# Row maxima on their way into the scores: one transpose and two DMAs in place of eight transposes, with a lead of 44 steps

## The chip, the core and the metric

One core of one Trainium2 chip. The metric is the device time of one execution in microseconds; the profile adds where it goes. TensorE (PE) multiplies, VectorE (DVE), ScalarE (ACT) and GpSimd (POOL) work on elements, SyncE (SP) issues most of the DMAs.

## What is computed

Two layers over 2048 rows of 256 numbers. Layer 0 is a linear attention with running sums and a ternary gate. Layer 1 is what this change touches: causal softmax attention with 16 heads of 16 numbers and an ALiBi bias, and beside it a gate that is a mixture of 8 experts, two for each row:

```python
scores = einsum('bqhd,bkhd->bhqk', q, k) / sqrt(16)
scores = where(causal, scores + slopes * (k - q), NEG)
attn = softmax(scores, axis=-1)
out = einsum('bhqk,bkhd->bqhd', attn, v).reshape(b, s, d) @ out_w.T + out_b
x = x + out * silu(moe(layernorm(x)))
```

## The kernel before, in words

The softmax subtracts each row's maximum, and the kernel makes the scores twice. The first time, A, a tile has 128 queries on the partitions and up to 512 keys beside them (`score_a`, L1519), and VectorE takes the maximum of each row (`reduce_a`, L1243). The second time, B, a tile has 128 keys on the partitions and up to 512 queries beside them (`score_b`, L1543), ScalarE takes its exponential (`exponential`, L843), and TensorE multiplies that with the values (`values`, L1584). In the diagonal tiles masks are added (L1553, L1563). The maxima enter B as three more rows of an operand: the B operand has 54 rows of positions and parts of q or k and three rows with the negative maxima of the queries, in three bf16-sized parts; the other operand has the constant UNIT there.

Heads go in 8 pairs. A pair has four chunks of 512 queries with 8, 16, 24 and 32 tiles, 80 in all, so there are 640 tiles of A and as many of B. One loop over steps n, written out on every engine in the same order, does A tile n and B tile n - LEAD. TensorE scores two steps at a time, at even n. A has three banks once the loop is under way (four up to step WIDE), B has two.

What a chunk m of A needs once it is done: VectorE makes the 128 x 8 maxima (L1251), GpSimd splits them in three parts (`maxima`, L566 to L574), TensorE turns them (`turn_maxima`, L1594) in step TURN_AT, 4 steps after the chunk's end (16, 16, 8, 4 in the first pair): for each of 2 heads and 4 query tiles one transpose of 128 x 3 into partitions 64 to 66 of bank 7. ScalarE copies the 3 x 1024 numbers from there straight into the operand (`max_rows`, L824), a step later. `score_b` waits for that copy (`mt_copied`) at a chunk's first tile.

Bank 7 has three users: the turns; the head transposes (`heads_out`, L1602), LEAD + 12 steps after a chunk's end, whose sums VectorE takes (L1259); and the down projections of the experts (`down`, L1492), in DOWN_AT, whose result VectorE takes too (L1155). They go in the order of the list BANK7: by step, and within a step turn, heads, down. Before each, TensorE waits until the last user's data has been read, the turn's by L824.

The experts run beside the loop, in 23 blocks of 256 rows, one about every 22 steps: SyncE fetches weights and rows (L462 to L464), `up` (L1478), ScalarE (L809, L815), VectorE (L1136, L1145), GpSimd's splits, `down`. Their steps don't depend on LEAD. At the end of the loop the output projections (L1615 to L1627) stand among the last B tiles, in the steps of END_AT; the rest of them follow the loop.

Of the kernel before, what the change touches and what calls it, by code (L numbers as in the profile page):

```python
# [13 lines left out]
F32, F16, BF16, I32 = mybir.dt.float32, mybir.dt.float16, mybir.dt.bfloat16, mybir.dt.int32  # L14
ALU = mybir.AluOpType
ACT = mybir.ActivationFunctionType
AX = mybir.AxisListType

P = 128
# [4 lines left out]
CH = 512  # L24
NC = S // CH
TC = CH // P
# [10 lines left out]
HALF_ROWS = P // 2  # L37
ROWS = POS + 3 * HD
ROWS_A = slice(0, ROWS)
ROWS_B = slice(HALF_ROWS, HALF_ROWS + ROWS + 3)  # L40
ROWS_MAX = slice(HALF_ROWS, HALF_ROWS + 3)
ROWS8 = POS * H // 2
SCORE, UNIT = 16.0, 1024.0

# [6 lines left out]
TOTAL = PAIRS * PER_PAIR  # L51
QUADS = 4
RING = 8
LEAD = 40
LAG = 3
WIDE = 40
SLOTS = 256
BLOCKS = (2 * S + E * (SLOTS - 1)) // SLOTS
FIRST_BLOCK, EVERY = 76, 22
# [30 lines left out]
TURN_AT = {chunk_end(m) + ((16, 16, 8, 4)[m] if m < NC else 4): m for m in range(NC * PAIRS)}  # L90
HEADS_AT = {chunk_end(m) + LEAD + 12: m for m in range(NC * PAIRS)}
BLOCK_AT = {FIRST_BLOCK + EVERY * b // 4 * 4: b for b in range(BLOCKS)}
# [13 lines left out]
STORE_AT = {n + 1: b for n, b in DOWN_AT.items()}  # L106
STEPS = TOTAL + LEAD
END_PAIRS = [2 * c + r for c in ORDER for r in range(2)]

MARKED, GAP, PLACED, EXPERTS_KNOWN, SORTED = 3, 8, 21, 24, 28  # L110
END_AT = {646: 0, 651: 1, 657: 2, 661: 3, 671: 4, 675: 5}
ADD_AT = {TOTAL - 10 + 3 * n: t
          for n, t in enumerate([2 * q + r for q in END_PAIRS for r in range(2)])}
GATHERS = NT
GATHER_AT = {TOTAL - 40 + 3 * n: n for n in range(NT)}
VALUES_AT = {PER_PAIR * p + LEAD + LAG + 3: p for p in range(1, PAIRS - 1)}
BANK7 = sorted([(n, 0, m) for n, m in TURN_AT.items()] + [(n, 1, m) for n, m in HEADS_AT.items()]
# [3 lines left out]
def ds(start, size):  # L121
    return bass.ds(start, size)


def build(nc, x, w_qkv0, w_out0, w_ffn, b_ffn, w_qkv1, b_qk1, b_v1, w_out1, b_out1, slopes, pos_rows, pick,
          masks, ident, table, gate_w, gate_b, w1, b1, w2, b2, out):
    ctx = ExitStack()
    with ctx:
        def sb(name, shape, dt=F32):
            return ctx.enter_context(nc.sbuf_tensor(name, shape, dt))  # L130

        def sem(name):
            return ctx.enter_context(nc.semaphore(name))
# [9 lines left out]
        OPS = sb("OPS", [P, 4, 2, S], F16)  # L143
# [11 lines left out]
        MASK = sb("MASK", [P, 6, P], BF16)  # L155
# [20 lines left out]
        NM = sb("NM", [P, 2, 2, TC])  # L176
        NR = sb("NR", [P, 2, 2, 2, TC])
        NP = sb("NP", [P, 2, 2, 3, TC], BF16)
        UNITS = sb("UNITS", [3, P], F16)
        RC = sb("RC", [P, 2, TC, 2])  # L180
        HS = sb("HS", [P, 2, TC, 2, HD + 1])
# [82 lines left out]


        PS = [ctx.enter_context(nc.psum_tensor(f"bank{i}", [P, CH], F32)) for i in range(8)]
        MTP = PS[7][ROWS_MAX, :].bitcast(BF16).rearrange("r (j n) -> r j n", j=2)

        w_in0, cast_in, w_ffn_in, w_out_in, w_q1_in = (
            sem("w_in0"), sem("cast_in"), sem("w_ffn_in"), sem("w_out_in"), sem("w_q1_in"))  # L270
# [26 lines left out]
        row_max, max_part, mt_ps, mt_copied, b_scored = (  # L297
            sem("row_max"), sem("max_part"), sem("mt_ps"), sem("mt_copied"), sem("b_scored"))
# [28 lines left out]
        raw_in = [sem("raw_in0"), sem("raw_in1")]  # L327
        last_in = [sem("last_in0"), sem("last_in1")]
        second_in = sem("second_in")
        x_in = [sem(f"x_in{c}") for c in range(NC)]  # L330

        block = ctx.enter_context(nc.Block())
# [23 lines left out]
        def _(sp):  # L356
# [34 lines left out]

            def load_rows(h, half, done):

                base = (HALF_ROWS + 3) * half
                sp.dma_start(OPS[base:base + POS, h % 4, :, :],
                             all_rows[h // 8, POS * (h % 8):POS * (h % 8) + POS, :, :]).then_inc(done, 16)

            def load_parts(h, half, cols, done):

                base = (HALF_ROWS + 3) * half  # L400
                for side in range(2):
                    sp.dma_start(OPS[base + POS:base + ROWS, h % 4, side, cols],
                                 parts[side, :, HD * h:HD * h + HD, cols]).then_inc(done, 16)
# [19 lines left out]
            for c in range(NC):  # L423
# [4 lines left out]
                for m in range(4):  # L428
                    side, half = m // 2, m % 2
# [9 lines left out]
            for h in range(4):  # L439
                sp.dma_start(OPS[ROWS_MAX, h, 1, :].rearrange("j (q t) -> j q t", q=NT),  # L440
                             UNITS[:, :].unsqueeze(1).broadcast_to([3, NT, P])).then_inc(second_in, 16)
# [217 lines left out]
        def _(act):  # L659
# [152 lines left out]
            def gate_linear(b, f):  # L812

                half = slice(SLOTS * f, SLOTS * f + SLOTS)
                act.activation(GT[:, b % 2, half], PS[5][:, 0:SLOTS], ACT.Identity, scale=1 / 8,  # L815
                               bias=BB[:, b % 2, 0, f:f + 1]).then_inc(gate_read, 1)
# [3 lines left out]
            def max_rows(m):  # L820

                act.wait_ge(mt_ps, m + 1)
                p, a = m // NC, ORDER[m % NC]
                act.activation(OPS[ROWS_MAX, ds(2 * p % 4, 2), 0, CH * a:CH * a + CH], MTP, ACT.Copy,  # L824
                               scale=1 / UNIT).then_inc(mt_copied, 1)

            def chunk_out(m):

# [28 lines left out]
            for n in range(STEPS):  # L857
                if n >= LEAD:
                    exponential(n - LEAD)
                    ended = ends_of(n - LEAD - LAG - 2) if n - LEAD >= LAG + 2 else None  # L860
                    if ended is not None:
                        chunk_out(ended)
                if n - 1 in TURN_AT:
                    max_rows(TURN_AT[n - 1])
                if n in TANH_AT:
                    gate_tanh(*TANH_AT[n])
                if n in GATE_AT:
                    gate_linear(*GATE_AT[n])
                if n - 1 in END_AT:
                    end_out(END_AT[n - 1])  # L870
            chunk_out(NC * PAIRS - 1)
# [460 lines left out]
        def _(pe):  # L1332
# [71 lines left out]
            for k in range(KK):  # L1404
                for o in range(KK):
                    last = pe.transpose(PS[6 + k][:, P * o:P * o + P], QF[:, o, P * k:P * k + P], IDN[:, :])
# [122 lines left out]
            def score_b(tile):  # L1529

                p, c = place_b(tile)[:2]
                bank, slot, b, k, off = b_place(tile)
                if tile < 2:
                    pe.wait_ge(a_reduced, WIDE - 1 + tile)
                else:
                    pe.wait_ge(b_exped, tile - 1)
                if tile % PER_PAIR == 0:
                    wait(pe, opb_in, 16 * 2 * 3 * p)
                if tile % PER_PAIR == OFF[c]:
                    pe.wait_ge(mt_copied, NC * p + c + 1)  # L1540
                    if tile == 0:
                        pe.wait_ge(second_in, 16 * 4 + 16 * 2 * 3)
                last = mm(bank[:, off:CH], OPS[ROWS_B, slot, 1, P * k:P * k + P],  # L1543
                          OPS[ROWS_B, slot, 0, CH * b + off:CH * b + CH], start=True, stop=k < TC * b)
                if k < TC * b:
                    last.then_inc(b_scored, 1)
# [42 lines left out]
            def turn_maxima(m):  # L1589

                pe.wait_ge(max_part, 5 * m + 5)
                for j in range(2):
                    for q in range(TC):
                        last = pe.transpose(MTP[:, j, P * q:P * q + P], NP[:, m % 2, j, :, q], MASK[:, 2, :],  # L1594
                                            tile_position=(0, HALF_ROWS))
                last.then_inc(mt_ps, 1)

            def heads_out(m):

# [147 lines left out]
```

## Time and profile before

| | us |
|---|---|
| median of 3 runs (791.77 to 793.76) | 793.2 |
| the profiled execution | 793.2 |
| its span, first to last instruction | 791.4 |

Of the span TensorE is busy 85%, VectorE 76%, ScalarE 64%, GpSimd 35%. Layer 0 and the projections of layer 1 take the first 180 us, the A and B loop runs to 766 us, and the last output projections follow. A row of a group of instructions names the line, the engine, output and input with shapes, the count, then busy time and mean duration, and the idle time of the engine before them with what ended it. Matmuls are pipelined, so the records of two overlap.

### The profile page before, as it was taken

What the parts mean: (1) busy time and instruction counts of PE and PEld (TensorE: products, weight loads), DVE (VectorE), ACT (ScalarE), POOL (GpSimd) and SP (SyncE); (2) the same over time, 40 slices, a digit from 0 to 9 for tenths busy, and PEclk for the clock granted to TensorE, in tenths of its full rate; (3) what the DMA queues carried; (4) which work ended last, traced back from release to release, by engine and by line L of the source; (5) the groups of instructions that cost most, each with busy time, mean ns of one, the idle gap of its engine ahead of it and who ended that gap; (6) DMA issues with size and microseconds to landing.
All of it is one profiled execution on the core that took longest, in us unless ns stands there. A gap on an engine that the chain in (4) does not pass through costs nothing.

```text
span 791.4 us, 15209 instructions
## 1 busy us (share of the span) xinstructions
PE 671.1 (85%) x5530; PEld 321.1 (41%) x5530; DVE 601.2 (76%) x1222; ACT 505.1 (64%) x990; POOL 279.2 (35%) x458
## 2 busy tenths in 40 slices
PE   2478868877789999989998888989899899878875
PEld 1235545433234444444444434444444444323333
DVE  5999877579687888788788778878887797777431
ACT  2276694762377767666776677677677678666540
POOL 2314442006735333332333334243333333377111
PEclk9788889995699999999999999999999999999996
DMA  9720323525349433333566633232336540332101
GB/s 290 249 87 0 100 75 122 189 98 187 150 143 144 123 95 107 93 100 96 98 109 84 124 92 117 78 111 86 113 100 107 95 107 17 130 122 82 41 27 41
DMA packets 75894, 85.68 MB, mean 108 GB/s; under 512 B 33209, under 2 KB 59324, under 8 KB 75452
## 3 DMA queue, kind: packets, MB, share of 16 engines
q1 hardware_dynamic: 71114, 74.05, 35.6%
q0 software_dynamic: 3280, 8.98, 3.6%
q10 hardware_dynamic: 1426, 1.67, 0.7%
q8 instruction: 44, 0.72, 0.4%
q14 instruction: 30, 0.25, 0.1%
HBM read 39.54 MB, written 27.53 MB: 85 GB/s over the span
## 4 chain that ended last, share of the span: by engine, by line
PE 54%; ACT 16%; DVE 14%; issue 6%; DMA 5%; SPq 3%; POOL 1%; POOLq 0%; DVEq 0%; ACTq 0%
PE bank L1584 14%; PE bank L1519 10%; PE bank L1478 7%; ACT PR L843 5%; DVE PM L1243 5%; PE bank L1350 4%; PE bank L1492 4%; PE bank L1543 4%; ACT OPS L824 3%; PE bank L1393 2%; PE bank L1627 2%; DMA OPS<-qk_parts 2%; DMA qk_parts<-TG 2%; PE bank L1602 2%; ACT U L832 1%
## 5 line engine op out<-in xcount | busy, mean ns | idle before, releaser
L843 ACT ACTIVATE PR<-bank 128x512 f32<-128x512 f32 (+3 forms) x640 | 314.5, 534 | 170.2 <-PE bank L1543 95.7
L1243 DVE TENSOR_REDUCE PM<-bank 128x1 f32<-128x512 f32 (+3 forms) x640 | 357.4, 603 | 62.1 <-PE bank L1519 45.5
L1543 PE MATMUL bank<-OPS 57*128 57x512 f16 (+3 forms) x640 | 199.3, 355 | 21.1 <-ACT PR L843 16.7
L1519 PE MATMUL bank<-OPS 54*128 54x512 f16 (+3 forms) x640 | 191.1, 366 | 11.4 <-DVE PM L1243 7.8
L1584 PE MATMUL bank<-PR,VS 128*17 128x512 f32 (+3 forms) x1280 | 156.0, 539 | 0.0
L1519 PEld LDWEIGHTS bank<-OPS 54*128 54x128 f16 x640 | 46.1, 95 | 168.5 <-DVE PM L1243 130.3
L1478 PE MATMUL bank<-WB 128*128 128x256 f16 x552 | 76.7, 275 | 1.9 <-DVE YT L1145 1.9
L621 POOL CAST POSB<-YT 128x256 f16<-128x256 f32 x46 | 18.2, 396 | 168.5 <-DVE YT L1145 168.5
L1543 PEld LDWEIGHTS bank<-OPS 57*128 57x128 f16 x640 | 52.7, 93 | 59.8 <-ACT PR L843 52.0
L1553 PE MATMUL bank<-MASK 64*128 64x64 bf16 x512 | 58.8, 196 | 0.0
L1478 PEld LDWEIGHTS bank<-WB 128*128 128x128 f16 x552 | 48.4, 98 | 19.9 <-issue 10.2
L1563 PE MATMUL bank<-MASK 64*128 64x64 bf16 x512 | 52.9, 191 | 0.0
L1553 PEld LDWEIGHTS bank<-MASK 64*128 64x128 bf16 x512 | 43.6, 99 | 18.6 <-issue 3.0
L1563 PEld LDWEIGHTS bank<-MASK 64*128 64x128 bf16 x512 | 44.3, 97 | 7.5 <-issue 1.1
L566 POOL TENSOR_TENSOR NP<-NM,NIL 128x8 bf16<-128x8 f32 x32 | 6.4, 200 | 108.9 <-DVE NM L1251 108.9
L1492 PE MATMUL bank<-POSB 128*128 128x256 f16 x276 | 34.1, 273 | 12.1 <-ACT OPS L824 9.2
L1350 PE MATMUL bank<-XT,VV 128*128 128x512 f16 x144 | 35.7, 412 | 9.9 <-issue 8.4
L824 ACT ACTIVATE OPS<-bank 3x1024 f16<-3x1024 bf16 x32 | 32.4, 1014 | 18.2 <-PE bank L1594 17.0
L1393 PE MATMUL bank<-VV,YT 128*128 128x256 f32 x64 | 22.0, 518 | 19.4 <-DVE YT L1015 19.4
L587 POOL DMA_INDIRECT x_rows<-XT,SLOT x32 | 31.5, 985 | 17.4 <-issue 9.0
L598 POOL DMA_INDIRECT W<-y_rows,SLOT x32 | 31.2, 975 | 17.0 <-issue 8.8
L609 POOL TENSOR_SCALAR WB<-WB 128x512 f32<-128x512 f32 x23 | 34.3, 1489 | 1.9
(185 smaller groups left out, 940.7 us busy)
## 6 DMA issues: line engine op xcount, KB each, us to landing
WB<-W SPq DMA_DIRECT2D x23, 512.0 KB
OPS<-qk_parts SPq DMA_DIRECT2D x60, 192.0 KB
x_rows<-PR SPq DMA_DIRECT2D x23, 256.0 KB, 3.2
WB<-in_w SPq DMA_DIRECT2D x23, 256.0 KB
y_rows<-XT SPq DMA_DIRECT2D x23, 256.0 KB, 2.8
W<-in_w SPq DMA_DIRECT2D x6, 512.0 KB, 7.8
XT<-in_b SPq DMA_DIRECT2D x23, 128.0 KB, 2.7
XO<-in_x SPq DMA_DIRECT2D x4, 512.0 KB, 13.0
```

The source lines that it names most:

```text
L824: act.activation(OPS[ROWS_MAX, ds(2 * p % 4, 2), 0, CH * a:CH * a + CH], MTP, ACT.Copy, scale=1 / UNIT).then_inc(mt_copied, 1)
L843: act.activation(PR[:, tile % RING, off:CH], PS[2 + tile % 2][:, off:CH], ACT.Exp, scale=1 / SCORE).then_inc(b_exped, 1)
L1243: dve.tensor_reduce(PM[:, c % 2, j, xq, gg:gg + 1], bank[:, 0:width], AX.X, ALU.max).then_inc(a_reduced, 1)
L1350: done = mm(out, w if weight_first else d, d if weight_first else w, start=first and k == 0 and j == 0, stop=last and k == KK - 1 and j == 2)
L1393: last = mm(PS[6 + r][:, D * q:D * q + D], OT0[:, k, P * (2 * r + q):P * (2 * r + q) + P], WO0[:, k, :], start=k == 0, stop=k == KK - 1)
L1478: last = mm(PS[5][:, SLOTS * part:SLOTS * part + SLOTS], W1B[b % 2][:, wp, col:col + P], XB[b % 2][:, dp, k, :], start=j == 0, stop=j == 5)
L1492: last = mm(PS[7][:, D * q:D * q + D], YP[:, par, y, f, rows], W2P[:, par, w, f], start=f == 0 and w == 0 and y == 0, stop=f == KK - 1 and ...
L1519: last = mm(bank[:, 0:width], OPS[ROWS_A, slot, 0, P * (TC * a + xq):P * (TC * a + xq) + P], OPS[ROWS_A, slot, 1, CH * gg:CH * gg + width] ...
L1543: last = mm(bank[:, off:CH], OPS[ROWS_B, slot, 1, P * k:P * k + P], OPS[ROWS_B, slot, 0, CH * b + off:CH * b + CH], start=True, stop=k < T ...
L1553: last = mm(bank[:, first:first + HALF_ROWS], MASK[0:HALF_ROWS, half, :], MASK[0:HALF_ROWS, 2, 0:HALF_ROWS], start=False, stop=half == 1)
L1563: last = mm(bank[:, first:first + HALF_ROWS], MASK[HALF_ROWS:P, half, :], MASK[HALF_ROWS:P, 2, HALF_ROWS:P], start=False, stop=half == 1)
L1584: last = mm(PS[4][32 * n:32 * n + HD + 1, off:CH], VS[:, (2 * p + j) % 4, k, :], PR[:, (first + n) % RING, off:CH], start=b > 0 and k0 == ...
```

## The change

Lines of the new kernel stand a few below those of the old one.

- `turn_maxima` makes one transpose of 128 x 24, all parts of both heads and four tiles, into partitions 0 to 23 of bank 7.
- `max_rows` copies the 24 x 128 numbers into a new buffer MT, of two halves. In ScalarE's step it now stands behind `gate_tanh` and `gate_linear`. It first waits until the DMAs out of the same half two chunks ago have landed.
- `rows_out`, new, one step later on ScalarE: two DMAs, one for each head, from MT into the three rows of the operand; each takes 12 rows of 128 numbers and makes 3 of 512.
- `score_b` waits for these DMAs (`mrow`) at a chunk's first tile.
- The three rows move from the front of the B operand to its end, so the other loads begin at partition 64.
- LEAD goes from 40 to 44, and so do WIDE and the steps of END_AT (4 later each).

```diff
--- before.py
+++ after.py
@@ -38,7 +38,7 @@
 ROWS = POS + 3 * HD
 ROWS_A = slice(0, ROWS)
 ROWS_B = slice(HALF_ROWS, HALF_ROWS + ROWS + 3)
-ROWS_MAX = slice(HALF_ROWS, HALF_ROWS + 3)
+ROWS_MAX = slice(HALF_ROWS + ROWS, HALF_ROWS + ROWS + 3)
 ROWS8 = POS * H // 2
 SCORE, UNIT = 16.0, 1024.0
 
@@ -51,9 +51,9 @@
 TOTAL = PAIRS * PER_PAIR
 QUADS = 4
 RING = 8
-LEAD = 40
+LEAD = 44
 LAG = 3
-WIDE = 40
+WIDE = 44
 SLOTS = 256
 BLOCKS = (2 * S + E * (SLOTS - 1)) // SLOTS
 FIRST_BLOCK, EVERY = 76, 22
@@ -108,7 +108,7 @@
 END_PAIRS = [2 * c + r for c in ORDER for r in range(2)]
 
 MARKED, GAP, PLACED, EXPERTS_KNOWN, SORTED = 3, 8, 21, 24, 28
-END_AT = {646: 0, 651: 1, 657: 2, 661: 3, 671: 4, 675: 5}
+END_AT = {650: 0, 655: 1, 661: 2, 665: 3, 675: 4, 679: 5}
 ADD_AT = {TOTAL - 10 + 3 * n: t
           for n, t in enumerate([2 * q + r for q in END_PAIRS for r in range(2)])}
 GATHERS = NT
@@ -176,6 +176,7 @@
         NM = sb("NM", [P, 2, 2, TC])
         NR = sb("NR", [P, 2, 2, 2, TC])
         NP = sb("NP", [P, 2, 2, 3, TC], BF16)
+        MT = sb("MT", [24, 2, P], F16)
         UNITS = sb("UNITS", [3, P], F16)
         RC = sb("RC", [P, 2, TC, 2])
         HS = sb("HS", [P, 2, TC, 2, HD + 1])
@@ -264,7 +265,7 @@
 
 
         PS = [ctx.enter_context(nc.psum_tensor(f"bank{i}", [P, CH], F32)) for i in range(8)]
-        MTP = PS[7][ROWS_MAX, :].bitcast(BF16).rearrange("r (j n) -> r j n", j=2)
+        MTP = PS[7][0:6 * TC, 256:256 + P // 2].bitcast(BF16)
 
         w_in0, cast_in, w_ffn_in, w_out_in, w_q1_in = (
             sem("w_in0"), sem("cast_in"), sem("w_ffn_in"), sem("w_out_in"), sem("w_q1_in"))
@@ -327,6 +328,7 @@
         raw_in = [sem("raw_in0"), sem("raw_in1")]
         last_in = [sem("last_in0"), sem("last_in1")]
         second_in = sem("second_in")
+        mrow = [sem(f"mrow{s}") for s in range(NC)]
         x_in = [sem(f"x_in{c}") for c in range(NC)]
 
         block = ctx.enter_context(nc.Block())
@@ -391,13 +393,13 @@
 
             def load_rows(h, half, done):
 
-                base = (HALF_ROWS + 3) * half
+                base = HALF_ROWS * half
                 sp.dma_start(OPS[base:base + POS, h % 4, :, :],
                              all_rows[h // 8, POS * (h % 8):POS * (h % 8) + POS, :, :]).then_inc(done, 16)
 
             def load_parts(h, half, cols, done):
 
-                base = (HALF_ROWS + 3) * half
+                base = HALF_ROWS * half
                 for side in range(2):
                     sp.dma_start(OPS[base + POS:base + ROWS, h % 4, side, cols],
                                  parts[side, :, HD * h:HD * h + HD, cols]).then_inc(done, 16)
@@ -820,9 +822,17 @@
             def max_rows(m):
 
                 act.wait_ge(mt_ps, m + 1)
+                if m >= 2:
+                    act.wait_ge(mrow[(m - 2) % NC], 32 * ((m - 2) // NC + 1))
+                act.activation(MT[:, m % 2, :], MTP, ACT.Copy, scale=1 / UNIT).then_inc(mt_copied, 1)
+
+            def rows_out(m):
+
                 p, a = m // NC, ORDER[m % NC]
-                act.activation(OPS[ROWS_MAX, ds(2 * p % 4, 2), 0, CH * a:CH * a + CH], MTP, ACT.Copy,
-                               scale=1 / UNIT).then_inc(mt_copied, 1)
+                act.wait_ge(mt_copied, m + 1)
+                for j in range(2):
+                    act.dma_start(OPS[ROWS_MAX, (2 * p + j) % 4, 0, CH * a:CH * a + CH].rearrange(
+                        "j (q t) -> j q t", q=TC), MT[3 * TC * j:3 * TC * j + 3 * TC, m % 2, :]).then_inc(mrow[m % NC], 16)
 
             def chunk_out(m):
 
@@ -860,12 +870,14 @@
                     ended = ends_of(n - LEAD - LAG - 2) if n - LEAD >= LAG + 2 else None
                     if ended is not None:
                         chunk_out(ended)
-                if n - 1 in TURN_AT:
-                    max_rows(TURN_AT[n - 1])
                 if n in TANH_AT:
                     gate_tanh(*TANH_AT[n])
                 if n in GATE_AT:
                     gate_linear(*GATE_AT[n])
+                if n - 1 in TURN_AT:
+                    max_rows(TURN_AT[n - 1])
+                if n - 2 in TURN_AT:
+                    rows_out(TURN_AT[n - 2])
                 if n - 1 in END_AT:
                     end_out(END_AT[n - 1])
             chunk_out(NC * PAIRS - 1)
@@ -1537,7 +1549,7 @@
                 if tile % PER_PAIR == 0:
                     wait(pe, opb_in, 16 * 2 * 3 * p)
                 if tile % PER_PAIR == OFF[c]:
-                    pe.wait_ge(mt_copied, NC * p + c + 1)
+                    pe.wait_ge(mrow[c], 32 * (p + 1))
                     if tile == 0:
                         pe.wait_ge(second_in, 16 * 4 + 16 * 2 * 3)
                 last = mm(bank[:, off:CH], OPS[ROWS_B, slot, 1, P * k:P * k + P],
@@ -1589,11 +1601,7 @@
             def turn_maxima(m):
 
                 pe.wait_ge(max_part, 5 * m + 5)
-                for j in range(2):
-                    for q in range(TC):
-                        last = pe.transpose(MTP[:, j, P * q:P * q + P], NP[:, m % 2, j, :, q], MASK[:, 2, :],
-                                            tile_position=(0, HALF_ROWS))
-                last.then_inc(mt_ps, 1)
+                pe.transpose(MTP, NP[:, m % 2, :, :, :].rearrange("p j i q -> p (j i q)"), MASK[:, 2, :]).then_inc(mt_ps, 1)
 
             def heads_out(m):
```

## Rows read from the trace of the kernel before

**Rows 1.** The page, part 1: busy us, share of the span, instructions.

```profile
PE 671.1 (85%) x5530; PEld 321.1 (41%) x5530; DVE 601.2 (76%) x1222; ACT 505.1 (64%) x990; POOL 279.2 (35%) x458
```

**Rows 2.** Stretches: length, busy us and instructions of each engine, clock, DMA, GB/s.

```profile
270.00:723.00 453.00, 415.04 (x4023) 191.69 (x4022) 364.98 (x748) 319.41 (x664) 169.39 (x316) 0.99 0.40 99
```

**Rows 3.** Waits of TensorE, 216 to 723 us: total us, times, longest.

```profile
PE bank L1602 <- ACT OPS L824: 12.3, 7, 2.0
PE bank L1543 <- ACT PR L843: 9.7, 27, 1.0
PE bank L1492 <- ACT OPS L824: 9.2, 5, 2.3
PE bank L1519 <- DVE PM L1243: 3.5, 12, 0.5
PE bank L1492 <- DVE HS L1259: 2.9, 3, 1.1
```

**Rows 4.** Timeline, turn with head transposes: start, us, instruction; last, next pair's turn.

```profile
349.45 0.61 PE L1594 MATMUL bank<-MASK,NP 128*3 128x128 bf16 x8
...
350.76 1.01 ACT L824 ACTIVATE OPS<-bank 3x1024 f16<-3x1024 bf16 x1
...
351.83 0.66 PE L1602 MATMUL bank<-IDN,U 128*128 128x128 f32 x4 [1.77 <-ACT OPS L824]
...
420.56 0.61 PE L1594 MATMUL bank<-MASK,NP 128*3 128x128 bf16 x8
```

**Rows 5.** Groups of instructions: busy us, mean ns, idle us before them.

```profile
L1243 DVE TENSOR_REDUCE PM<-bank 128x1 f32<-128x512 f32 (+3 forms) x640 | 357.4, 603 | 62.1 <-PE bank L1519 45.5 <-PE bank L1553 14.3
...
L1594 PE MATMUL bank<-MASK,NP 128*3 128x128 bf16 x256 | 20.3, 225 | 1.0 <-POOL NP L574 1.0
```

**Rows 6.** Timeline, head transposes with a down projection.

```profile
392.89 0.66 PE L1602 MATMUL bank<-IDN,U 128*128 128x128 f32 x4
...
394.45 1.48 PE L1492 MATMUL bank<-POSB 128*128 128x256 f16 x12 [0.91 <-DVE HS L1259]
```

**Rows 7.** Timeline of ScalarE: an exponential of 128 elements.

```profile
379.86 0.27 ACT L843 ACTIVATE PR<-bank 128x128 f32<-128x128 f32 x1
```

**Rows 8.** Timeline of ScalarE's DMA issues at the start.

```profile
1.67 0.45 ACTq L664 DMA_DIRECT2D BRW<-in_b_ffn  x1
2.15 0.79 ACTq L664 DMA_DIRECT2D BRW<-in_b_out  x1
```

**Rows 9.** Timeline, a fourth chunk: turn, exponentials 86 and 87, scores of 92.

```profile
308.25 0.61 PE L1594 MATMUL bank<-MASK,NP 128*3 128x128 bf16 x8
...
310.02 0.56 ACT L843 ACTIVATE PR<-bank 128x256 f32<-128x256 f32 x2
...
313.61 0.39 PE L1543 MATMUL bank<-OPS 57*128 57x512 f16 x1
```

**Rows 10.** Small DMA's landing; DMA share (last but one) of two stretches; a turn and a fetch.

```profile
DMA to landing us min/median/max: 2.5/2.9/7.8
...
240.00:250.00 10.00, 6.37 (x13) 1.00 1.07 120
...
310.00:320.00 10.00, 4.92 (x9) 1.00 0.10 39
...
379.58 0.61 PE L1594 MATMUL bank<-MASK,NP 128*3 128x128 bf16 x8
...
381.93 0.73 SPq L462 DMA_DIRECT2D WB<-W  x1
```

**Rows 11.** Timeline of TensorE at the first B tile.

```profile
206.07 0.58 PE L1543 MATMUL bank<-OPS 57*128 57x512 f16 x1 [2.35 <-DMA OPS<-qk_parts]
...
207.11 1.01 PE L1594 MATMUL bank<-MASK,NP 128*3 128x128 bf16 x8
```

**Rows 12.** Timeline of TensorE, four B tiles near the end.

```profile
750.49 0.60 PE L1543 MATMUL bank<-OPS 57*128 57x512 f16 x2
...
753.09 0.87 PE L1543 MATMUL bank<-OPS 57*128 57x512 f16 x2 [0.47 <-ACT PR L843]
```

## The prediction

> **What bounds the kernel now.** I read the page's engine shares first, then the loop by stretch, the waits of TensorE, and the timeline where it waits. TensorE is the busiest engine [rows 1], and in the attention loop, 270 to 723 us, it has 415 of 453 us, VectorE 365, ScalarE 319 [rows 2]. So the loop is TensorE's, with VectorE some 50 us behind it. What TensorE waits for there is little and nearly all of one kind [rows 3]: 12.3 us before L1602 and 9.2 us before L1492, both for the copy of L824; then 9.7 us for exponentials, 3.5 us for reductions and 2.9 us for the sum of L1259. The reader is to see in [rows 4] what the first is: eight transposes of maxima, a ScalarE copy that starts 1.3 us after them and takes 1.01 us, and the head transposes right behind, which need the same bank and start 2.4 us after the maxima's. From that turn to the one a pair of heads later there are 80 steps in 71.1 us [rows 4], 0.89 us a step.
>
> Where do these waits come from? A turn comes 4 steps after a chunk's end, head transposes LEAD + 12 steps after it. In steps modulo 80, turns stand at 12, 28, 52, 4, head transposes (LEAD 40) at 60, 76, 20, 52. So in 7 steps (132, 212, ... 612) a turn and head transposes share a step: the 7 waits of L1602. In 5 steps (172, 324, 348, 412, 588) a turn and a down projection do: the 5 waits of L1492.
>
> **The change part by part.**
> Seven of eight transposes go. One matmul record of L1594 is 0.22 us, eight of them 0.61 us [rows 4, 5], so each further one costs (0.61 - 0.22) / 7 = 0.056 us; the moving side stays 128 wide. 7 x 0.056 = 0.39 us a turn, in 30 turns within the loop: 11.8 us of TensorE.
>
> LEAD 44 puts head transposes at 64, 0, 24, 56: none shares a step with a turn. That takes away 12.3 us [rows 3]. They now meet down projections in 6 steps (104, 216, 304, 456, 480, 544) where it was 3 (236, 260, 500). Such a meeting costs TensorE a wait for L1259, 2.9 us for three [rows 3], 0.91 us in [rows 6]: 3 more are +2.9 us.
>
> The copy becomes 24 x 128 in place of 3 x 1024. The nearest row with 128 elements is an exponential of 0.27 us [rows 7], against 1.01 us: 0.74 us less. In the 5 turns that share a step with a down projection this comes off the wait: 5 x 0.74 = 3.7 us. That the copy now stands behind gate_tanh and gate_linear delays it only in steps 92, 244, 268, 332, 508, 532, where nothing waits in bank 7: nothing.
>
> The two DMAs a turn are issued by ScalarE. No DMA of its queue stands in the loop; at the start one issue takes 0.45 us, at most 0.79 [rows 8]. Two are 0.9 us in which no further exponential starts, though the one before (0.6 us) can run on beside them. ScalarE thus loses 0.27 + 0.9 = 1.17 us at a turn where it lost 1.01, now in two pieces. Behind the issue stands the next exponential, and for that TensorE waits with two banks; its whole wait for exponentials now is 9.7 us [rows 3]. Bounds: -9.7 us (all goes) to 32 x (2 x 0.79 + 0.27 - 1.01) = +27 us (each issue at its longest and all of it on the path). I take 0, nearest the equal sums 1.17 and 1.01.
>
> The wait of TensorE moves from the copy to both DMAs' landing. For the first three chunks of a pair there are 10 steps or more from issue to use. For the fourth (8 of 32) the issue is at step 86 and the use at 92. In [rows 9] the exponential of step 86 starts at 310.02, so both issues are made by 310.9; the pair of step 92 is scored at 313.61. The nearest transfer, 3 KB from SBUF to SBUF, lands 2.5 us after its issue at best, 2.9 as a rule, 7.8 at worst [rows 10]. The second DMA would land at 310.47 + 2.9 = 313.4: 0.2 us to spare. Nothing at best; at worst 7.8 gives 310.47 + 7.8 - 313.61 = 4.7 us each, 8 x 4.7 = 38 us. The queues are full in some stretches (DMA share 1.07 at 240 to 250 us, where the first such turn stands) and empty in others (0.10 at 310 to 320) [rows 10]. I take three of eight in such company at 1.5 us and small change for the rest, 5 us. Queued behind that wait are TensorE's next scores, values and expert matmuls: everything.
> The Trainium skill, "DMA: Bandwidth & Descriptors", section "Anatomy of one DMA", puts the fixed part of a DMA at about 2.0 us on GpSimd's path; an estimate by that page lands the second at 312.5, the term is zero and the time 5 us lower. Against it stands the same page's section "Issuing engines are not separate DMA queues": transfers issued from ScalarE share the 16 engines with SyncE's and interleave with them, and the 7.8 us of [rows 10] agrees. The row is for like traffic, so it decides.
>
> **The ends of the loop.** The first B tile waits until 206.07 for its operands; TensorE sits 2.35 us [rows 11]. Four more A tiles ahead of it fit there nearly, at 0.6 us each of VectorE [rows 5], and the turn of 1.01 us at 207.11 moves ahead of the wait: -1 us. (Bounds 0 and -3.4.) At the end four B tiles more have no A beside them: 750.49 to 753.09 are four tiles in 2.6 us [rows 12], 0.65 us each, where a step of the loop takes 0.89. But B's 640 tiles start when they did and four fewer are in the loop: 4 x (0.65 - 0.89) is -1 us, and with end stages in the same stretch I take 0.
>
> **Sum.** TensorE: -11.8 - 12.3 - 3.7 + 2.9 = -24.9 us. Not all becomes time: as its 453 us shrink to some 428, VectorE's 365 rise from 81% to 85% of it, and waits of 9.7 + 3.5 us grow. I take four fifths: -20. Start -1, landing +5: -16. The profiled execution took 793.2 us with a span of 791.4, and it is the median of the runs shown: 793.2 - 16 = 777.
>
> **Rivals.**
> (a) Less converts: without its stalls TensorE runs into VectorE and the exponentials, and only half of 24.9 shows: 793.2 - 12.5 - 1 + 5 = 785. For it: after a stall VectorE and ScalarE have emptied their work, so part of a stall was slack for others. Against: TensorE's gap-free stretches.
> (b) All converts and the rows land in time: 793.2 - 24.9 - 1 = 767, and 764 if exponentials also come earlier. For it: waits for L1243 on the matmul's side are only 3.5 us.
> (c) The other side, slower: rows of the fourth chunk land late. Each landing beyond 3.1 us after the second issue holds TensorE directly. Gains are 21 us, over 8 chunks 2.6 us each, so it decides from a landing of 5.7 us on average; at 7.8 the sum is -21 + 38: 810. For it: the 7.8, and fetches of experts beside some of these turns, as 512 KB at 381.93 with the turn at 379.58 [rows 10]. Against: the median of 2.9.
> (d) Issues hold ScalarE longer: 1.6 us for two, nothing beside them, half of the +27 on the path, and landings later by as much: 793.2 - 16 + 14 = 791, and up to 800. For it: 0.79 in [rows 8]. Against: ScalarE has 30% of the loop idle.
> That the change doesn't do what it says would be a turn still meeting head transposes; the step numbers exclude it.
>
> **How the numbers follow.** Forecast 777 with its own range 771 to 783: chance 0.48. (a) 783 to 789: 0.17. (b) 764 to 771: 0.13. (c) above 795: 0.07. (d) 789 to 800: 0.15. The range leaves out the lowest of (b), (c) and the upper half of (d): 767 to 791. What a measurement of this kernel tells from no change is 0.3%, 2.4 us. Faster than 790.8: forecast, (a), (b) and two fifths of (d), 0.84; within: 0.06; slower than 795.6: 0.10.
>
> **What would show it.** After: L1594 with 32 matmuls; no wait of L1602 for the copy; 5 waits of L1492 for it, near 1.1 us each; 6 waits of L1492 for L1259, near 1 us; the copy at 0.27 us; ScalarE's issues at 0.45 us in the loop; waits of L1543 for a DMA in at most 8 places, 5 us in all; 80 steps in 68 to 69 us instead of 71.1; the granted clock unchanged in the loop. I am wrong if waits for exponentials grow beyond 15 us (d), if those for the rows go beyond 10 us (c), or if TensorE's idle time in the loop stays while its work falls (a).

## The result and the profile after

The changed kernel takes 816.75 us (median of 4 runs, 815.41 to 822.51) against 793.48 us for the kernel before on the same chip: ratio 1.0306, 95% interval 1.026 to 1.0354. It is 23 us slower where 777 us were forecast, outside the range of 767 to 791. The profiled execution took 820.4 us with a span of 818.6.

The page of the kernel after, part 1, to be held against [rows 1]:

```profile
PE 685.5 (84%) x5305; PEld 317.7 (39%) x5306; DVE 604.4 (74%) x1222; ACT 478.4 (58%) x990; POOL 279.4 (34%) x458
```

TensorE has 224 matmuls fewer and yet 14 us more of busy time. ScalarE has 27 us less: its copies shrank, and a DMA's issue is not counted as busy. The waits of TensorE in the loop of the kernel after, 190 to 740 us (total us, times, longest):

```profile
PE bank L1555 <- ACT PR L853: 28.3, 45, 1.3
PE bank L1555 <- DMA OPS<-MT: 9.5, 5, 3.9
PE bank L1504 <- DVE HS L1271: 5.3, 6, 1.3
PE bank L1504 <- ACT MT L827: 3.5, 4, 1.0
```

In [rows 3] the scores of B (L1543 there, L1555 here) waited 9.7 us for exponentials, in 27 waits up to the last turn, and for no transfer. Up to the last turn here, 216 to 748 us, it is 28.1 us in 44. The 12.3 us of L1602 have no row any more. What came instead is threefold: exponentials that are late 45 times, rows that are late 5 times, and a lower clock (columns as in [rows 2]):

```profile
270.00:748.00 478.00, 429.96 (x3937) 192.05 (x3938) 376.10 (x763) 306.47 (x685) 174.13 (x322) 0.96 0.41 96
```

The granted clock was 0.99 in [rows 2]. Summed over 5 us stretches from 215 to 740 us, (1 - granted clock) x 5 us comes to 21.4 us after and 3.4 us before. I call this sum the lost clock below; each stretch with a clock of 0.50 stands at 1.2 GHz, the lower of the two levels.

**The late exponentials.** Timeline of ScalarE after, around a turn (start, us, instruction, idle time before it):

```profile
245.31 0.25 ACT L827 ACTIVATE MT<-bank 24x128 f16<-24x128 bf16 x1
245.63 0.60 ACT L853 ACTIVATE PR<-bank 128x512 f32<-128x512 f32 x1
245.64 1.47 ACTq L834 DMA_DIRECT2D OPS<-MT  x2
247.16 1.16 ACT L853 ACTIVATE PR<-bank 128x384 f32<-128x384 f32 x3 [0.93 <-issue]
```

The two issues hold ScalarE's queue for 1.47 us. The exponential ahead of them runs on beside them for 0.60 us, and then ScalarE stands still for 0.93 us with work ready ("issue": nothing that the profile shows was waited for). All 64 issues by their line, ns min/median/max:

```profile
L834 ACTq DMA_DIRECT2D OPS<-MT x64: 714/722/882, 196.7 to 744.5; - x64
```

So one costs 0.72 us, not the 0.45 us that the sum took from [rows 8]. Of the 29 us that TensorE waits for exponentials in the loop, 23.7 us (31 of 46 waits) end within 4 us behind the start of such an issue.

**The late rows.** They are late in 5 of the 8 fourth chunks. Timeline of the one that was to be almost free, by [rows 9]:

```profile
313.82 1.60 SPq L404 DMA_DIRECT2D OPS<-qk_parts  x2
...
315.71 1.50 ACTq L834 DMA_DIRECT2D OPS<-MT  x2
...
322.79 0.58 PE L1555 MATMUL bank<-OPS 57*128 57x512 f16 x1 [2.15 <-DMA OPS<-MT]
```

From the end of the second issue (317.2) to the scores it is 5.6 us. What lay in the way shows in 1 us stretches of the kernel after (last three columns: clock, mean share of the 16 DMA engines, GB/s):

```profile
314.00:315.00 1.00, 1.00 (x15) 0.78 (x12) 0.94 (x3) 0.81 (x2) 0.00 (x0) 1.00 1.19 278
315.00:316.00 1.00, 1.00 (x19) 0.56 (x20) 0.32 (x1) 0.59 (x3) 0.00 (x0) 1.00 0.22 21
...
321.00:322.00 1.00, 0.00 (x0) 0.00 (x0) 0.36 (x1) 0.00 (x0) 0.91 (x1) 1.00 0.18 69
322.00:323.00 1.00, 0.21 (x2) 0.16 (x4) 0.00 (x0) 0.00 (x0) 0.00 (x0) 0.87 0.02 5
```

The head parts that SyncE fetches at 313.82 keep flowing at a share of 0.11 to 0.23 for seven microseconds, and TensorE goes on when they end. A mean share of 0.2 over 16 engines is as much as three engines that are full, and behind such engines the rows would wait; that it is so is my reading, since the profile has only the mean. The kernel before shows the same slow tail at the same place, one row of it:

```profile
313.00:314.00 1.00, 1.00 (x12) 0.24 (x11) 0.88 (x2) 1.00 (x3) 1.00 (x1) 1.00 0.20 82
```

The prediction read 0.10 over 310 to 320 [rows 10] as empty. At the longest wait the engines are full instead (timeline, then stretch, of the kernel after):

```profile
398.55 0.58 PE L1555 MATMUL bank<-OPS 57*128 57x512 f16 x1 [3.94 <-DMA OPS<-MT]
...
399.70 1.46 PE L1490 MATMUL bank<-WB 128*128 128x256 f16 x6
```

```profile
395.00:400.00 5.00, 1.45 (x8) 0.65 (x9) 0.70 (x2) 0.83 (x2) 2.17 (x3) 0.78 1.32 86
400.00:405.00 5.00, 4.91 (x29) 1.73 (x28) 2.47 (x5) 2.69 (x7) 0.00 (x0) 0.50 0.14 30
```

There a fetch of 512 KB (390.77) and a DMA transpose (392.20) went out beside and right behind the rows (390.26), and head parts had been fetched ahead of them at 388.00, as at the other turn; this row alone doesn't tell which of them held the rows. The reader is to see in the second stretch what such a gap costs beyond itself: TensorE had been busy 1.45 of 5 us, and then runs 5 us at 1.2 GHz. Six matmuls of L1490 take 1.46 us there; at 2.4 GHz the same six take 0.83 us, as the row at 406.37 us of the kernel with lead 42 shows below (granted clock 1.00). The Trainium skill, "TensorE: Matmul & The Clock Gate", section "HAM oscillation — how this bites in real kernels", tells of a kernel whose clock goes to half when TensorE waits for DMAs; by that rule, the traces here agree, with the 0.50 behind the 3.94 us.

**The lower clock** isn't only the rows' doing. Of the 21.4 us of lost clock in the loop 8.6 stand right behind two of the five waits for rows, the 2.15 and the 3.94 us. Some 10 us stand in six places right behind waits for exponentials of 0.8 to 1.3 us (they end at 256.5, 362.2, 438.4, 478.5, 632.0 and 653.0, each 2.2 us behind the start of an issue), and 1.7 us behind a wait of 2.6 us for an expert's rows. Nor does the length of a wait decide alone: the kernel before has 13 waits of 1.4 to 2.4 us between 215 and 740 us, and its clock fell behind two of them; over 450 to 460 us, with the 2.3 us of [rows 3] in it, it is 1.00.

### The profile page after: what moved, and what is told of

Same layout as the page of the kernel before. It is cut to its first block, busy times and chain, and to the rows that moved or that the text cites. A ratio compares the mean times of both kernels' runs of the same rounds, so it can differ in the third digit from the quotient of the medians.

```text
span 818.6 us, 14854 instructions
## 1 busy us (share of the span) xinstructions
PE 685.5 (84%) x5305; PEld 317.7 (39%) x5306; DVE 604.4 (74%) x1222; ACT 478.4 (58%) x990; POOL 279.4 (34%) x458
## 4 chain that ended last, share of the span: by engine, by line
PE 52%; DVE 12%; ACT 10%; POOL 7%; issue 7%; DMA 7%; ACTq 3%; SPq 1%; POOLq 0%; DVEq 0%
PE bank L1596 13%; PE bank L1531 10%; PE bank L1490 8%; ACT PR L853 6%; PE bank L1555 5%; PE bank L1504 4%; POOL x_rows L589 4%; DMA OPS<-MT 4%; PE bank L1362 3%; ACTq L834 3%; PE bank L1635 2%; POOL W L600 2%; PE bank L1405 2%; DVE PM L1255 2%; PE bank L1610 2%
## 5 line engine op out<-in xcount | busy, mean ns | idle before, releaser
L1555 PE MATMUL bank<-OPS 57*128 57x512 f16 (+3 forms) x640 | 206.9, 366 | 48.5 <-ACT PR L853 34.8
L1531 PE MATMUL bank<-OPS 54*128 54x512 f16 (+3 forms) x640 | 196.4, 374 | 8.9 <-DVE PM L1255 5.3
L1596 PE MATMUL bank<-PR,VS 128*17 128x512 f32 (+3 forms) x1280 | 162.4, 559 | 0.5 <-ACT PR L853 0.5
L1555 PEld LDWEIGHTS bank<-OPS 57*128 57x128 f16 x640 | 53.9, 94 | 95.4 <-ACT PR L853 77.4
L1490 PE MATMUL bank<-WB 128*128 128x256 f16 x552 | 78.8, 281 | 4.4 <-DMA WB<-x_rows 2.6
L1565 PE MATMUL bank<-MASK 64*128 64x64 bf16 x512 | 59.6, 198 | 0.0
L1490 PEld LDWEIGHTS bank<-WB 128*128 128x128 f16 x552 | 49.0, 100 | 20.1 <-issue 7.1
L1575 PE MATMUL bank<-MASK 64*128 64x64 bf16 x512 | 53.9, 193 | 0.0
L1504 PE MATMUL bank<-POSB 128*128 128x256 f16 x276 | 36.6, 286 | 9.6 <-DVE HS L1271 5.3
L1504 PEld LDWEIGHTS bank<-POSB 128*128 128x128 f16 x276 | 26.2, 102 | 17.0 <-DVE HS L1271 6.8
```

Of the source, the lines that this page charges most:

```text
L1490: last = mm(PS[5][:, SLOTS * part:SLOTS * part + SLOTS], W1B[b % 2][:, wp, col:col + P], XB[b % 2][:, dp, k, :], start=j == 0, stop=j == 5)
L1504: last = mm(PS[7][:, D * q:D * q + D], YP[:, par, y, f, rows], W2P[:, par, w, f], start=f == 0 and w == 0 and y == 0, stop=f == KK - 1 and ...
L1531: last = mm(bank[:, 0:width], OPS[ROWS_A, slot, 0, P * (TC * a + xq):P * (TC * a + xq) + P], OPS[ROWS_A, slot, 1, CH * gg:CH * gg + width] ...
L1565: last = mm(bank[:, first:first + HALF_ROWS], MASK[0:HALF_ROWS, half, :], MASK[0:HALF_ROWS, 2, 0:HALF_ROWS], start=False, stop=half == 1)
L1575: last = mm(bank[:, first:first + HALF_ROWS], MASK[HALF_ROWS:P, half, :], MASK[HALF_ROWS:P, 2, HALF_ROWS:P], start=False, stop=half == 1)
L1596: last = mm(PS[4][32 * n:32 * n + HD + 1, off:CH], VS[:, (2 * p + j) % 4, k, :], PR[:, (first + n) % RING, off:CH], start=b > 0 and k0 == ...
```

## The experiments

**Leaving the transfers out.** `rows_out` goes, and with it its waits. The three rows stay zero, so the maxima are left out of the scores, and the exponential's scale is made 1000 times smaller to keep it finite; this kernel doesn't compute the result. Four more DMAs ahead of the loop fill the rows with zeros.

```diff
-                if n - 2 in TURN_AT:
-                    rows_out(TURN_AT[n - 2])
...
-                    pe.wait_ge(mrow[c], 32 * (p + 1))
+                    pe.wait_ge(mt_copied, NC * p + c + 1)
```

> The changed kernel without its 64 row DMAs: the three rows of maxima stay zero, the first tile of a chunk waits for the short copy (the exponential's scale is made 1000 times smaller so that it stays finite; the maxima are left out of the scores, all instructions have their old sizes). Theory I (the two issues on ScalarE, 1.47 us a turn, delay exponentials) and theory L (landing of the DMAs delays the first score of a chunk) both expect 770 to 778 us: the gain that was forecast, without the landing term. Theory S (the longer lead and the moved steps of bank 7 cost by themselves) expects 800 us or more.

Measured 771.71 us (768.28 to 775.37), ratio 0.9728 [0.965, 0.9806]; span 766.5. TensorE's waits, 190 to 740 us:

```profile
PE bank L1553 <- ACT PR L853: 11.7, 29, 1.6
```

And the scores of B over the whole execution, with the idle time before them and what ended most of it, first after, then here:

```profile
L1555 PE MATMUL bank<-OPS 57*128 57x512 f16 (+3 forms) x640 | 206.9, 366 | 48.5 <-ACT PR L853 34.8
L1553 PE MATMUL bank<-OPS 57*128 57x512 f16 (+3 forms) x640 | 200.7, 358 | 19.8 <-ACT PR L853 12.8
```

The transpose, the lead and the short copy bring 22.5 us against the kernel before on this chip. Everything that was lost sits in the two DMAs of a turn. The profiled executions of the kernel after and of this one differ by 52.1 us of span. TensorE has 22.0 us more of waits for exponentials (34.8 against 12.8), 9.5 us for rows, and 24.4 us more of busy time (685.5 against 661.1) for the same matmuls; that is 55.9 us, and its other idle time is 3.8 us less. Most of the busy time is clock: (1 - granted clock) weighed with TensorE's busy time, over the whole execution, is 58.6 us in the one and 38.1 in the other, 20.5 us apart. The last 4 us of busy time I can't place.

**The issues alone.** The kernel before, with the two DMAs issued on ScalarE as in the change, into partitions that nothing reads, and waited for by no engine in the loop but ScalarE two chunks later.

```diff
+                if n - 2 in TURN_AT:
+                    rows_out(TURN_AT[n - 2])
```

> The kernel before, unchanged in transposes, copy and lead, and besides two DMAs a turn of the same shape issued by ScalarE, a step after the copy, from a zero buffer into unused partitions; no engine of the loop waits for them. Theory I expects 810 to 825 us (793 and 17 to 32: 1.47 us a turn on ScalarE, 47 us in all, a third to two thirds on the path). Theory L expects 793 to 796 us.

Measured 819.29 us (813.49 to 821.97), ratio 1.0291 [1.0207, 1.0376]. Waits of TensorE:

```profile
PE bank L1562 <- ACT PR L858: 23.8, 48, 1.1
PE bank L1621 <- ACT OPS L829: 12.3, 7, 2.0
```

Two small DMAs a turn that TensorE never waits for cost 25 us, 0.78 us a turn. Over the whole execution the scores of B wait 31.0 us for exponentials where they waited 16.7, first here, then before:

```profile
L1562 PE MATMUL bank<-OPS 57*128 57x512 f16 (+3 forms) x640 | 205.3, 363 | 36.1 <-ACT PR L858 31.0
L1543 PE MATMUL bank<-OPS 57*128 57x512 f16 (+3 forms) x640 | 199.3, 355 | 21.1 <-ACT PR L843 16.7
```

Those 14.3 us are half of the 27.8 us between the two spans. The other half is busy time for the same matmuls, 685.3 us against 671.1, with a lost clock of 14.7 us against 3.4: no transfer is waited for here, and the clock falls all the same. The old meeting of turn and head transposes is unchanged at 12.3 us. This run doesn't part the issues from the transfers' own traffic; the issues on GpSimd do, below.

**The issues on SyncE.** From chunk 2 on, SyncE issues the rows, a step earlier.

```diff
+                if n - 1 in TURN_AT and TURN_AT[n - 1] >= 2:
+                    rows_out(TURN_AT[n - 1])
```

> The changed kernel with the row DMAs of chunks 2 to 31 issued by SyncE, whose queue otherwise fetches experts and operands; chunks 0 and 1 still by ScalarE. Theory I expects 772 to 785 us, some waits for late rows included, since SyncE's transposing issues of 2 to 4 us stand in the same queue. Theory L expects 805 us or more, as the DMAs land no earlier. Theory S expects 800 or more.

Measured 813.08 us (ratio 1.0265 [1.018, 1.0351]). The expectation of 772 to 785 missed, and the time is in the range of its rival, that the transfers land no earlier (805 or more); the waits of TensorE:

```profile
PE bank L1565 <- DMA OPS<-MT: 35.2, 7, 10.0
PE bank L1565 <- ACT PR L863: 6.8, 23, 0.6
```

ScalarE is relieved: 28.3 us of waits for exponentials become 6.8. But the rows now stand in SyncE's queue behind its expert loads. Timeline of this kernel:

```profile
226.82 1.83 SPq L466 DMA_TRANSPOSE WB<-x_rows  x1
228.70 1.67 SPq L492 DMA_DIRECT2D OPS<-MT  x2
231.54 0.58 PE L1565 MATMUL bank<-OPS 57*128 57x512 f16 x1 [9.98 <-DMA OPS<-MT]
```

The lost clock is 30.5 us. One wait was exchanged for another. The Trainium skill, "DMA: Bandwidth & Descriptors", section "Issuing engines are not separate DMA queues", says that issuing from several engines saves only the time to initiate, usually small beside the DMA. The first half agrees with this run; the second does not carry over to these transfers, where 0.72 us of issue stand on an engine that TensorE waits for.

**The lead alone.** The kernel before with LEAD and WIDE 44 and END_AT 4 later, nothing else; run on two chips.

```diff
-LEAD = 40
+LEAD = 44
```

> The kernel before with LEAD and WIDE 44 and END_AT four steps later, eight transposes and direct copy as they were. The forecast's terms give 793 - 12 (head transposes and turns no longer share a step) + 3 (more meetings with down projections) - 1, four fifths of it: 783 to 786 us. Theory S expects 797 us or more.

> The kernel before with the longer lead alone (values 44 steps behind the scores, END_AT 4 later), once more beside the others on one chip: 783 to 786 us, ratio 0.988 to 0.992, if the first measurement (784.97 us) was no accident of its chip; TensorE's waits for the exponentials near 13 us as before.

Measured 784.97 us, ratio 0.9895 [0.985, 0.994], and 789.66 us, ratio 0.9898 [0.9851, 0.9944], where the kernel before took 796.92 us on the second chip. The time in us expected for the repeat missed with the chip; the ratio holds. Waits of TensorE in the first:

```profile
PE bank L1543 <- ACT PR L843: 12.8, 31, 1.6
PE bank L1492 <- ACT OPS L824: 5.9, 4, 1.5
PE bank L1492 <- DVE HS L1259: 5.4, 6, 1.3
```

The wait of L1602 is gone, three more meetings of heads and down projections came, as forecast. A small part of the change's diff, three constants, is faster than the kernel before by 1%, and than the changed kernel by 4%.

**Other leads.** If 44 moved the steps apart, so might 46 in the changed kernel or 42 in the kernel before. END_AT moves with them by two steps, WIDE stays at 44 and 40.

```diff
-LEAD = 44
+LEAD = 46
```

> The changed kernel with LEAD 46 (END_AT two steps later, WIDE 44 as it was): two steps, 1.7 us, more for the landing, and head transposes in steps that neither turns nor down projections use. Both theories of the rows expect less waiting for them, 9.5 us down to about 2, and no wait of down projections for head sums (5.3 us): 798 to 806 us. If ScalarE's issues are all that counts, 810 us or more.

> The kernel before with LEAD 42 (END_AT two steps later, WIDE 40): eight transposes and direct copy stay, but head transposes now share a step with neither turns nor down projections. That takes 12.3 and 2.9 us of TensorE's waits away, four fifths of it time: 779 to 783 us, a few us below LEAD 44 alone (785). If such waits are slack for the other engines, 788 us or more.

Both missed, by far: 892.02 us (ratio 1.1219 [1.1143, 1.1296]) and 850.45 us (1.0701 [1.0623, 1.0778]). The first row of TensorE's waits in the kernel with lead 42:

```profile
PE bank L1543 <- ACT PR L843: 53.5, 124, 1.0
```

and its timeline of TensorE where it happens:

```profile
405.37 0.62 PE L1584 MATMUL bank<-PR,VS 128*17 128x256 f32 x8
405.82 0.61 PE L1594 MATMUL bank<-MASK,NP 128*3 128x128 bf16 x8
406.37 0.83 PE L1478 MATMUL bank<-WB 128*128 128x256 f16 x6
...
408.24 0.39 PE L1543 MATMUL bank<-OPS 57*128 57x512 f16 x1 [0.23 <-ACT PR L843]
409.21 0.39 PE L1543 MATMUL bank<-OPS 57*128 57x512 f16 x1 [0.59 <-ACT PR L843]
```

`values` runs once in four steps, and where it falls depends on the lead. With a lead of 2 modulo 4 it falls on the multiples of 4, on which turns, up and down projections stand already. TensorE then does two microseconds of other work in a row, gives ScalarE no scores meanwhile, and waits for the exponentials after. That the meeting is the cause was read from the timeline and from both kernels showing it (wait for exponentials 71.1 us with 46), not tried apart. These 124 short waits leave the clock nearly alone: with lead 42 the lost clock is 6.8 us.

**The fetch out of the way.** The changed kernel, with the load of head parts that stood ahead of the fourth chunk's rows moved from step 4 to step 16 of a pair.

```diff
-                for half, r, at in ((0, 0, 4), ...
+                for half, r, at in ((0, 0, 16), ...
```

> The changed kernel with one load moved: SyncE loads the next pair's first operand 16 steps into a pair instead of 4, so its 384 KB no longer flow beside the fourth chunk's row DMAs (issued at step 86, that is 6 of the next pair). Theory Q (the rows queue behind that load on the few DMA engines that carry it, for 6 to 7 us) expects the waits for rows to fall from 9.5 us to under 2 and, with the half clock that follows such a wait, 800 to 808 us. Theory L0 (a DMA of 12 rows of 256 bytes takes that long by itself) expects 814 us or more.

Measured 799.85 us (797.88 to 806.51), ratio 1.0085 [1.0046, 1.0124]. Waits of TensorE:

```profile
PE bank L1555 <- ACT PR L853: 35.3, 50, 1.9
...
PE bank L1555 <- DMA OPS<-MT: 0.6, 1, 0.6
```

One moved load takes the wait for rows from 9.5 to 0.6 us and the time down by 17 us, just under the expected 800 to 808. So it was that load that held the rows, at the longest wait too: the fetch of 512 KB and the DMA transpose still go out beside them there (382.39 and 383.81, the rows at 382.69). The time fell by about twice the wait, but not by more waits saved: those for exponentials grew by 7 us (28.3 to 35.3). It is TensorE's busy time that fell, by 15.1 us (685.5 to 670.4), with the lost clock going from 21.4 to 10.5 us.

**The issues on GpSimd.** The same move as to SyncE, to a third queue; then with the fetch at step 16 too; then with two places of GpSimd's order mended.

```diff
+                if n - 2 in TURN_AT and TURN_AT[n - 2] >= 2:
+                    rows_out(TURN_AT[n - 2])
```

> The changed kernel with all row DMAs issued by GpSimd, which is idle two thirds of the time. Theory I (the issues hold ScalarE) expects ScalarE's part of the loss to go, 15 to 20 us with the clock's share, and the waits for rows to stay at 10 to 20 us: 790 to 803 us. Theory L expects 805 to 815 us.

Measured 796.92 us, ratio 1.0024 [0.9985, 1.0063], as expected. Waits of TensorE:

```profile
PE bank L1566 <- DMA OPS<-MT: 16.5, 7, 5.7
PE bank L1566 <- ACT PR L866: 8.9, 26, 1.4
```

The same 64 transfers flow here, and the waits for exponentials are 8.9 us where they were 28.3: it was their issues on ScalarE that made the exponentials late, and not their traffic.

> The changed kernel with both mends: GpSimd issues the row DMAs, and the next pair's first operand is loaded at 16 instead of 4. If theories I (issues on ScalarE) and Q (rows queue behind that load) name the whole loss, it comes near the kernel without row DMAs (772 us): 773 to 782 us, with waits for rows under 4 us in all and waits for exponentials near 10 us. If something else of the DMAs costs, it stays at 790 us or more.

Measured 791.8 us (784.54 to 795.1), ratio 0.9945 [0.991, 0.9981]: the expectation (773 to 782) missed by 10 us, and its rival, that something else costs, has it (790 or more). GpSimd's queue held the rows as SyncE's had: those of chunk 2 were issued 10.3 us after their copy, behind ten scatters, those of the last chunk 6.9 us after it, behind gathers; near both TensorE ran at half clock, around 230 to 240 and 705 to 730 us. So the rows of chunk 2 went behind the first four of these scatters, when the copy is just done, and those of the last chunk a step earlier:

```diff
-            scatter(range(11, NT))
+            scatter(range(11, 13))
+            rows_out(2)
+            scatter(range(13, NT))
...
-                if n - 2 in TURN_AT and TURN_AT[n - 2] >= 2:
-                    rows_out(TURN_AT[n - 2])
+                at = n - (1 if n > TOTAL else 2)
+                if at in TURN_AT and TURN_AT[at] >= 3:
+                    rows_out(TURN_AT[at])
```

> The kernel with the row transfers on GpSimd and the fetch moved to step 16 (791.8 us), with two places of GpSimd's queue changed: the rows of chunk 2 are issued right behind the scatters that the copy waits for and not behind eight more, and the rows of the last chunk one step earlier, ahead of the last gather. In the run before, TensorE had half its clock at 225 to 245 and 700 to 730 us, behind rows issued 10.3 and 6.9 us after their copies. Theory Q (GpSimd's queue order made both): some 20 us of half clock go, an estimate of 8 to 12 us, with no wait for rows over 3 us: 776 to 785 us, and waits for rows under 5 us in sum. Rival (the cost lies in GpSimd's own work beside VectorE and in the clock, which falls without these waits): 789 us or more, waits for rows over 8 us.

Measured 784.34 us (780.3 to 789.7), ratio 0.9838 [0.9789, 0.9887] on the chip where the kernel before took 796.92 us and the lead alone 789.66. Waits of TensorE:

```profile
PE bank L1569 <- ACT PR L869: 9.9, 28, 1.6
...
PE bank L1569 <- DMA OPS<-MT: 4.8, 4, 2.4
...
PE bank L1618 <- POOL NP L576: 3.9, 1, 3.9
```

The time is in the range of the theory of the queue's order, and the wait for rows fell from 10.1 to 4.8 us. But the clock did not come back as that theory has it: the lost clock was 23.9 us and is 21.6. At the loop's end the low clock begins, in both, at a wait of 3.9 us for GpSimd's maxima (the last row), and not at the rows. Without the mend it goes on to 733 us, through a wait for rows of 2.0 us and one for exponentials of 1.4 us, and between 700 and 735 us 15.4 us are lost; with it the clock is back at 719 us, and 8.5 us are lost. The 6.8 us lost between 225 and 245 us shrink to 1.7. Against that stand 5.1 us more between 245 and 700 us, most of it behind waits for rows of 2.4 us (at 252.0) and 1.6 us (at 384.3), and 4.4 us between 215 and 225 us, where the low clock of the start lasts longer. So the two places gave back some 12 us of clock, and others took 9.5. Why is open: in the run before, a wait for rows of 1.6 us at 383.1 left the clock at 1.00. This is the fastest version that keeps the whole result, yet its interval overlaps that of the lead alone; that the single transpose is worth its DMAs at all isn't shown. What is left is the last row: the maxima of the last chunk wait in GpSimd's queue.

## Why the prediction was wrong

**The step that failed is the term for ScalarE's issues.** It took 0 between bounds of -9.7 and +27 us, on the ground that the sums of 1.17 and 1.01 us a turn were equal. First, its size: with 0.72 us an issue and 0.25 us for the copy a turn costs ScalarE 1.72 us, and 32 x (1.72 - 1.01) = 22.7 us. [rows 8] had both 0.45 and 0.79 for like issues, and the larger was the nearer. Second, the ground: even busy time and issue time in equal amounts aren't alike, since the issues stand between two exponentials, with only two banks of scores behind. The upper bound was the honest value: 25 us for the issues alone, and 28 us from the kernel without transfers (771.71) to the one with its rows in time (799.85). That 22.7 us come near the 25 is in part luck: only half of them are waits for exponentials, and the other half is TensorE's busy time at a lower clock, which no term had. That is rival (d), which had the mechanism and a chance of 0.15, but put only half of the +27 on the path: 791, and at most 800.

**The landing term was too small, and stood at the wrong places.** Forecast 5 us in at most 8 places; it was 9.5 us in 5 places, longest 3.9 us. This is the mechanism of rival (c), with a chance of 0.07. The one turn worked out in detail (0.2 us to spare) waited 2.15 us. Its slack was larger than reckoned: TensorE was ready at 320.6, 4.2 us behind the start of the second issue (about 316.5), where 3.1 were forecast. But the landing took 6.3 us where 2.9 were taken, since the share of 0.10, a mean over 10 us and 16 engines, hid a load that flowed on. Moving that load showed the whole price, 17 us, the clock included.

**The clock was taken as unchanged**, and isn't a term of the sum. TensorE's busy time rose by 24.4 us against the same matmuls without transfers, some 20 of it by the clock. It fell behind two of the waits for rows and in six places behind late exponentials. Rivals (c) and (d) together, each with its clock, make the result: -22.5 us for what the change saves, +28 for the issues, +17 for the late rows. These are the steps from one run to the next, so that they add up to the whole (+22.5, measured +23.3) proves nothing; they tell the sizes. The three runs stand beside medians of the kernel before of 794.2, 795.0 and 793.5 us, so chips add about a microsecond, and the split between the last two would differ by the order in which they are taken. At 816.75 us the time lies above what any single rival allowed, (c) at its worst 810.

**What held.** One transpose of 0.23 us a turn where eight took 0.61; the copy at 0.25 us (0.27 forecast); no wait of the head transposes for a copy; 4 waits of down projections for the copy, 3.5 us (5 at 1.1 us forecast); 6 waits for the sum of L1271, 5.3 us (near 1 us each). The saving itself: forecast 793.2 - 20 - 1 = 772 us without the landing term, measured 771.71. Rival (a), that less converts, has nothing for it there. From the copy at 359.43 to that of a pair later at 435.93 it was 76.5 us for 80 steps, where 68 to 69 were forecast, and 64.4 us without the transfers; over seven pairs, from the fourth copy to the last, the mean is 71.1 us, where it was 68.8 before and is 64.3 without them.

The signs for being wrong were named rightly: waits for exponentials beyond 15 us (28.3 in the loop), for rows 10 us (9.5, just below).

Not tried: one DMA for both heads in place of two, and the changed kernel with its old lead of 40. So the transpose by itself, without the lead, has no measurement here.

## What to carry to other kernels

Price a DMA by what its issue does to the engine that issues it, as an instruction of 0.7 us in that engine's order; ask whether the engine that sets the end waits for that queue, and if two prices stand in the trace, take the one of the more alike transfer. Moving the issue moves the question: on SyncE and GpSimd the rows came late behind what those queues held, and only the place within the queue made it good. Before a transfer with little time to spare, look at 1 us stretches for a low, steady DMA share, and look at the granted clock behind a wait of TensorE, since it can be paid again there: one moved load was worth twice its waits here, while in the kernel before 11 of 13 waits of 1.4 to 2.4 us left the clock alone.

## What the runs showed of the hardware

- The issue of a transfer of 12 rows of 256 bytes within SBUF holds ScalarE's queue 0.72 us (714 to 882 ns in 64), SyncE's as long (697 to 1092 ns in 60, median 716) and GpSimd's 0.57 us (545 to 656 ns in 64); on ScalarE the exponential ahead of it runs on beside it (0.60 us at 245.63).
- Beside a load that flows at a mean share of 0.11 to 0.23 of the DMA engines for 7 us, two 3 KB transfers landed 6.3 us after the second issue's start, as the load ended. With the load moved 12 steps later the waits for them fell from 9.5 to 0.6 us.
- TensorE's granted clock stood at 0.50 for 5 us and more behind a wait of 3.94 us, and at 0.54 for 5 us behind one of 2.15 us. It also fell for 3 to 4 us behind single waits of 0.8 to 1.3 us, six times in the changed kernel, and did not behind one of 2.3 us in the kernel before.
- At the loop's end of the kernel without transfers it fell behind waits of 0.47 and 1.59 us (706 to 708) and stood at 0.50 until 724, though TensorE was busy 10.0 of the 10 us from 710 to 720. Behind the 3.94 us above it was back after 10 us. Why it took longer here is open.
- Two steps of lead in the wrong class modulo 4 cost 55 us (42) and some 75 us (46) in a loop whose work is otherwise the same.
